# Retention and gated feed-forward over 32 sequences: GpSimd's order of states and weight casts, and half of the projection weights cast straight into the sum region for sequence 1

**Profile.** How to read it: one execution, slowest core, us unless ns; L and a number is a source line. 1 busy time by engine, 2 the same in 40 slices (tenths; PEclk the granted TensorE clock), 3 DMA queues, 4 the chain that set the end, 5 groups by cost and what they waited for, 6 DMA issues and landing times.

```text
span 3064.1 us, 49243 instructions; the slowest of 8 cores (3052.0 to 3064.1 us)
## 1 busy us (share of the span) xinstructions
PE 2962.5 (97%) x17222; PEld 1518.0 (50%) x17544; DVE 1453.8 (47%) x3208; ACT 473.7 (15%) x792; POOL 560.8 (18%) x755
## 2 busy tenths in 40 slices
PE   6988999899999999999999999999999999999999
PEld 4654444444466544444456654444445664444444
DVE  6874232224377643443547654435354765332323
ACT  2222111111022210010102220101011221010110
POOL 4441301112023130110103222201011324000000
PEclk9999999999999999999999999999999999999999
DMA  9999688989920158778680026796966013858676
GB/s 268 140 151 153 178 268 224 239 225 243 301 85 29 70 173 280 247 234 294 221 296 29 17 100 221 234 292 224 301 222 204 29 43 124 273 190 292 207 249 217
DMA packets 165516, 596.64 MB, mean 195 GB/s; under 512 B 63776, under 2 KB 64544, under 8 KB 110496
## 3 DMA queue, kind: packets, MB, share of 16 engines
q1 hardware_dynamic: 83232, 519.86, 51.7%
q0 software_dynamic: 74688, 58.94, 11.1%
q10 hardware_dynamic: 7360, 14.68, 2.4%
HBM read 572.25 MB, written 75.50 MB: 211 GB/s over the span
## 4 chain that ended last, share of the span: by engine, by line
PE 89%; DVE 5%; issue 4%; DMA 2%; POOL 1%; SPq 0%; DVEq 0%; POOLq 0%
PE pb L1115 41%; PE pb L1180 20%; PE pb L962 11%; PE pb L953 6%; PE pb L1150 5%; DMA sb_xt<-xq 2%; PE pb L1008 1%; PE pb L1024 1%; DVE sb_ut L711 1%; DVE sb_st L628 1%; PE pb L971 1%; PE pb L997 1%; PE pb L981 1%; DVE sb_xn L662 1%; DVE sb_ha L691 0%
## 5 line engine op out<-in xcount | busy, mean ns | idle before, releaser
L1115 PE MATMUL pb<-sb_xn,sb_ring 128*128 128x512 bf16 x6017 | 1328.2, 379 | 18.5 <-DVE sb_ha L856 11.2
L1115 PEld LDWEIGHTS pb<-sb_xn,sb_ring 128*128 128x128 bf16 x6144 | 600.6, 98 | 734.5 <-issue 17.1
L856 DVE SCALAR_TENSOR_TENSOR sb_ha<-pb,sb_silu 128x512 bf16<-128x512 f32 x384 | 265.4, 691 | 728.1 <-PE pb L1115 728.1
L608 ACT ACTIVATE sb_silu<-pb 128x512 f32<-128x512 f32 x384 | 229.2, 597 | 1617.5 <-PE pb L1115 1617.5
L1180 PE MATMUL pb<-sb_ring,sb_ha 128*128 128x512 bf16 x1225 | 288.4, 379 | 1.2
L1180 PE MATMUL pb<-sb_ring,sb_sums 128*128 128x512 bf16 x1225 | 272.4, 379 | 1.2
L473 POOL TENSOR_TENSOR sb_rt<-sb_ut,sb_gm 128x384 bf16<-128x384 f32 x128 | 127.9, 999 | 597.7 <-DVE sb_ut L711 586.1
L962 PE MATMUL pb<-sb_xn,sb_ring 128*128 128x512 bf16 x964 | 221.6, 382 | 9.5 <-issue 8.5
L962 PE MATMUL pb<-sb_xn,sb_sums 128*128 128x512 bf16 x960 | 218.8, 380 | 10.3 <-issue 10.2
L533 POOL DMA_DIRECT2D out<-sb_xt x48 | 26.3, 548 | 927.9 <-DVE sb_xt L785 857.2
L1180 PEld LDWEIGHTS pb<-sb_ring,sb_ha 128*128 128x128 bf16 x1248 | 122.1, 98 | 147.2
(11 more groups left out here) (107 smaller groups left out, 2397.0 us busy)
## 6 DMA issues: line engine op xcount, KB each, us to landing
sb_ring<-s_gu SPq DMA_DIRECT2D x192, 1024.0 KB, 7.5
sb_ring<-s_n SPq DMA_DIRECT2D x182, 1024.0 KB, 6.1
sb_xt<-xq SPq DMA_DIRECT2D x64, 512.0 KB, 10.8
sb_xt<-x SPq DMA_DIRECT2D x64, 512.0 KB, 10.4
out<-sb_xt POOLq DMA_DIRECT2D x60, 512.0 KB, 11.5
sb_ring<-s_d SPq DMA_DIRECT2D x24, 1024.0 KB, 7.6
s_gu<-wgu POOLq DMA_DIRECT2D x12, 1024.0 KB, 48.2
sb_ring<-s_a SPq DMA_DIRECT2D x9, 1024.0 KB, 6.9
```

The costliest lines, as they stand in the source:

```text
L608: e.activation(silu[fm % 2][:], pb[(2 * fm) % 3][:], AF.Silu, scale=INV127).then_inc(g_ev, 1)
L856: e.scalar_tensor_tensor(ha[:, 512 * fm:512 * (fm + 1)], pb[(2 * fm + 1) % 3][:], INV127 * INV127, silu[fm % 2][:], ALU.mult, ALU.mult).th ...
L1115: m = e.matmul(pb[tile % 3][:], wt[:, o:o + 128], xn_at(i, kc), start=kc == 0, stop=kc == 7)
```

**Timings so far.**

| | before |
|---|---|
| time, median of 3 runs | 3074.39 us |
| lowest, highest | 3067.56, 3229.45 us |
| the profiled execution's own time | 3065.93 us |
| span of its slowest core | 3064.1 us (cores 3052.0 to 3064.1) |
| TensorE (PE) busy | 2962.5 us, 97% |
| VectorE (DVE) busy | 1453.8 us, 47% |
| GpSimd (POOL) busy | 560.8 us, 18% |
| ScalarE (ACT) busy | 473.7 us, 15% |
| DMA queue q1 (loads) | 519.86 MB, 51.7% of 16 engines |
| DMA queue q0 (software, casts and stores) | 58.94 MB, 11.1% of 16 engines |

**Reference program.**

```python
x = L0_attn_x                       # (32, 2048, 1024) fp32, 16 heads of 64
xn = layernorm(x)
# retention: q, k, v = xn @ W.T, D[i, j] = gamma_h ** (i - j) for i >= j, else 0
y = (q @ k.T * D) @ v               # per head
y = groupnorm(y over tokens and head dim) * gn_w + gn_b
attn = y @ wo.T
# feed-forward, int32 weights times 1/127, hidden size 3072
h = silu(xn @ w_gate.T) * (xn @ w_up.T)
out = x + attn + h @ w_down.T
```

**Patch.** GpSimd's order within a step of sequence 0 changes: the state of the pair comes first, then the fp32 tile cast, then the casts of gate, up and down weights into scratch. At most 17 of these 20 are issued before step 14 and at most 18 before the last state; the rest follow it. The casts of the first half of the projection weights into s_a (6 of 12) move into blocks 1, 2 and 3, at given gate/up steps. The second half is no longer cast to s_a and loaded from there for sequence 1: late in block 3 six casts write it straight into `sums`, and SyncE stores it from there to s_a during the retention of sequence 1, for sequences 2 and 3. Waits on these casts (s_cast) and stores (a_st) are added.

```diff
--- before.py
+++ after.py
@@ -28,6 +28,7 @@
 SUM_ORDER = (0, 1, 2, 3, 4, 5, 6, 12, 7, 13, 8, 14, 9, 15, 10, 11)
 COMBINED = ((0, 2, 4), (1, 3, 5), (6, 7))
 N_AT = {q: n for n, q in enumerate((0, 2, 4, 1, 3, 5, 6, 7))}
+STAGE_A = {1: ((20, 0), (22, 1)), 2: ((18, 2), (20, 3), (22, 4)), 3: ((18, 5),)}
 LN_EPS = 1e-5
 GN_EPS = 1e-5
 INV127 = 1.0 / 127.0
@@ -171,6 +172,8 @@
         ring_in = [sem(f"ring_in{i}") for i in range(R)]
         raw_in = [sem(f"raw_in{i}") for i in range(12)]
         staged_a = sem("staged_a")
+        a_st = sem("a_st")
+        s_cast = [sem(f"s_cast{i}") for i in range(3)]
         last_st = sem("last_st")
         staged_gu = [sem(f"staged_gu{i}") for i in range(NW)]
         s_in = [sem(f"s_in{i}") for i in range(3)]
@@ -224,7 +227,10 @@
             return ring[slot_of[(kind, s, 0)]][:] if hf == 0 else sums[:, 4096 * i:4096 * (i + 1)]
 
         def proj_in(kind, s, hf):
-            return landed[(kind, s, 0)] if hf == 0 else (s_in[("v", "q", "k").index(kind)], 16 * s)
+            i = ("v", "q", "k").index(kind)
+            if hf == 0:
+                return landed[(kind, s, 0)]
+            return (s_cast[i], 32) if s == 1 else (s_in[i], 16 * (s - 1))
 
         def d_block(f, q, a, c):
 
@@ -351,13 +357,14 @@
                         e.wait_ge(n_st[1], 32 * 4)
                     src = dram["s_n"][b]
                 else:
-                    e.wait_ge(staged_a, 16 * 12)
+                    e.wait_ge(staged_a, 16 * 6)
                     src = dram["s_a"][("v", "q", "k").index(kind)]
                 e.dma_start(out=ring[i % R][:], in_=src).then_inc(ring_in[i % R], 16)
 
             def sums_load(s, kind):
 
                 e.wait_ge(d_pe, d_pe0(4 * s - 1) + (3, 12, 15)[kind])
+                e.wait_ge(a_st, 48)
                 e.dma_start(out=sums[:, 4096 * kind:4096 * (kind + 1)],
                             in_=dram["s_a"][3 + kind]).then_inc(s_in[kind], 16)
 
@@ -410,7 +417,12 @@
                 ring_load(i)
                 if loads[i][0] == "k":
                     for k in range(3):
-                        sums_load(loads[i][1], k)
+                        if loads[i][1] > 1:
+                            sums_load(loads[i][1], k)
+                if loads[i] == ("gu", 4, 0):
+                    for k in range(3):
+                        e.wait_ge(s_cast[k], 32)
+                        e.dma_start(out=dram["s_a"][3 + k], in_=sums[:, 4096 * k:4096 * (k + 1)]).then_inc(a_st, 16)
 
             for t, a, ch, step in ((0, 0, 1, 1), (1, 0, 1, 1), (0, 1, 0, 3), (1, 1, 0, 3),
                                    (0, 1, 1, 5), (1, 1, 1, 5), (0, 0, 0, 6), (1, 0, 0, 6)):
@@ -437,10 +449,17 @@
                             in_=src.rearrange("p (a n) -> a p n", a=4)).then_inc(done, 16)
 
             def stage_a(j):
-                hf, part, kind = j // 6, j // 3 % 2, j % 3
-                e.dma_start(out=dram["s_a"][3 * hf + kind][:, 2048 * part:2048 * (part + 1)].rearrange(
+                part, kind = divmod(j, 3)
+                e.dma_start(out=dram["s_a"][kind][:, 2048 * part:2048 * (part + 1)].rearrange(
                     "p (a n) -> a p n", a=2), in_=dram["wa"][j].rearrange("p (a n) -> a p n", a=2)
                     ).then_inc(staged_a, 16)
+
+            def cast_in(j):
+
+                part, kind = divmod(j - 6, 3)
+                o = 4096 * kind + 2048 * part
+                e.dma_start(out=sums[:, o:o + 2048].rearrange("p (a n) -> p a n", a=2),
+                            in_=dram["wa"][j].rearrange("p (a n) -> p a n", a=2)).then_inc(s_cast[kind], 16)
 
             def ln_scale(n):
                 e.wait_ge(ln_v, 23 * n + 23)
@@ -486,15 +505,15 @@
                 for u in range(NU):
                     c, g = divmod(u, 4)
                     n = a_ln_chunk(s, c)
+                    if u > 0:
+                        state(s, 2 * u - 2)
+                    if s == 0 and u < 3:
+                        cast(3 * u + 3)
                     if s == 0 and u >= 2:
 
-                        while 14 * staged < 20 * (u - 1):
+                        while 14 * staged < 20 * (u - 1) and staged < (17 if u < 14 else 18):
                             stage(staged)
                             staged += 1
-                    if s == 0 and u < 3:
-                        cast(3 * u + 3)
-                    if u > 0:
-                        state(s, 2 * u - 2)
                     if s == 0 and u < 3:
                         cast(3 * u + 4)
                     if n == 1 and g == 2:
@@ -512,6 +531,9 @@
                         ln_apply(n, 3)
                 state(s, NP - 2)
                 state(s, NP - 1)
+                while s == 0 and staged < NW + 8:
+                    stage(staged)
+                    staged += 1
                 e.wait_ge(gn_v, 17 * s + 14)
                 e.tensor_tensor(gs[:, 24:32], gs[:, 16:24], cst["mhalf"][:, 0:8], ALU.pow).then_inc(gn_p, 1)
                 e.wait_ge(gn_v, 17 * s + 17)
@@ -528,14 +550,20 @@
                         ln_scale(n)
                         for mt in range(4):
                             ln_apply(n, mt)
+                    for fm, j in STAGE_A.get(f, ()):
+                        e.wait_ge(h_ev, 24 * f + fm)
+                        stage_a(j)
+                    if f == NC4 - 1:
+                        e.wait_ge(d_pe, d_pe0(f) + 18)
+                        for kind in range(3):
+                            cast_in(6 + kind)
+                            cast_in(9 + kind)
                     for mt, step in ((2, 5), (3, 5), (0, 6), (1, 6)) if NCL <= f < NF - 1 else ():
                         e.wait_ge(d_ev, d_ev0(f) + 2 * step + mt % 2 + 1)
                         e.dma_start(out=dram["out"][f, mt], in_=xt[mt][:]).then_inc(out_st[mt], 16)
                     for mt in range(4) if f < NCL else ():
                         e.wait_ge(d_ev, d_ev0(f) + 2 * mt + 2)
                         e.dma_start(out=dram["out"][f, mt], in_=xt[mt][:]).then_inc(out_st[mt], 16)
-                    for j in range(6 * f - 6, 6 * f) if 1 <= f < 3 else ():
-                        stage_a(j)
             for mt in range(4):
                 e.wait_ge(out_st[mt], 16 * (NF - 1))
 
@@ -733,6 +761,8 @@
 
             def token_sums(f, j):
 
+                if f == NC4 and j == 0:
+                    e.wait_ge(a_st, 48)
                 if f == NCL and j == 0:
                     e.wait_ge(n_st[0], 16 * 4)
                     e.wait_ge(n_st[1], 32 * 4)
```

**Outcome.** Slower: a run takes 0.6% more time than it did.

| | before | after |
|---|---|---|
| median of 20 runs each, side by side | 3069.31 us | 3088.36 us |
| ratio after / before | | 1.006 (95% interval 1.0045 to 1.0076) |
| the profiled execution's own time | 3065.93 us | 3066.85 us |
| span by core | 3052.0 to 3064.1 us | 3044.9 to 3065.2 us |
| PE busy | 2962.5 us | 2964.3 us |

The kernel after is 0.6% slower, where 0.8% faster was forecast. Some executions of either kernel run with a whole die at a lower clock and take 3100 to 3640 us; ratios and ranges leave them out, and "undisturbed" means one of the others. The profiled execution is not a usual one. In 13 of the 16 executions that the ratio rests on, some pair of neighbouring cores has a mean granted clock of 0.990 or less, and those executions have a median of 3088.3 us. The three without took 3066.85, 3070.49 and 3072.25 us; the profile is the first of them.

The account below looks back on a forecast made before the run. TensorE, busy 97% of the span, was taken to bound the kernel, leaving only its idle and slow-clock time. Terms 15 + 5 + 2 + 14 - 12 = 24 us off about 3070 gave 3046 us, range 3022 to 3076.

Parts of the forecast that it names:

- a gain of 14 us: Feed-forward blocks 1 and 2: six projection casts remain, issued earlier, so x-load waits of 21.98 and 25.54 us shrink; 14 us back.
- The price of casting straight into the sum region: Start of sequence 1: six casts replace three plain loads while DMA is 0.99 busy, k's weights land late; cost 12 us.
- The states ahead of the casts: First retention stage: states no longer wait behind casts; 15 us of idle, 5 us of clock, 2 us from fp32 tile casts.
- forecast clock of the retention stage: 154 to 306 us: granted clock of 0.97 and 0.91 should rise with states first, estimated 5 us more.
- The strongest way to slower: Start of sequence 1: casts land late, k's weights near 900 us, 35 us and slow clock, block gains partial; 3082 us.

**Why the prediction was wrong.**

The prediction took 24 us off about 3070 us, for 3046 us and 0.8% faster; the kernel after measured 3088.36 us and 0.6% slower.

**Main cause: the six casts of the first half of the projection weights, moved into the gate/up steps of blocks 1, 2 and 3.** With these six left out (their loads read other scratch of the same size), and everything else of the change kept, the kernel took 3039.84 to 3044.14 us, 1.0% under the kernel before, and TensorE was busy 77.00 of 77, 76.00 of 76 and 70.00 of 70 us in the three stretches where the profile of the kernel after idles 9.3, 8.0 and 10.6 us. So the kernel without them is where the forecast of 3046 us was, and the three executions of the kernel after in which no pair of cores had a low mean clock took 3067 to 3072 us, 23 to 32 us more; the rest of the way to 3088 us goes with that clock (below). The prediction had booked this move as a gain of 14 us, because the chain before waited 21.98 and 25.54 us for x loads that ran beside six such casts each. That was the step that failed: it moved the casts away from the x loads without asking what they would then run beside. Instead of 14 us gained, about 12 us were lost: with GpSimd's order changed alone, and the casts left in their old place, the kernel took 3055 to 3060 us, against the same 3067 to 3072 us (on another chip, and with the casts into the sum region in it). Where they now stand, the combined down weights are stored to scratch, VectorE waits for those stores before it may combine the next tile, and the output stores and x loads come after VectorE. The 1792 KB store took 73.9 us with the casts and 32.3 us without (37.5 us in the kernel before), the output stores 33.9 and 9.9 us. The x load in the chain fell to 4.88 us, as the prediction wanted, and TensorE waited all the same.

**Why so few casts do so much.** They have two column halves outermost. The one of block 3, which runs without another, took 62.5 us for 512 KB: at its end, 46 packets kept 0.8 of one engine busy over 10 us. The Trainium skill, "DMA: Bandwidth & Descriptors", section "Why a DMA increments its semaphore by 16 and not by 1", says that a transfer runs on the largest number of engines, up to 16, that divides the slowest dimension of both access patterns; by that rule it would be two here. The trace agrees: over the whole of this cast at most two of its packets are in flight for over 99% of the time. With the 128 rows outermost, up to 16 are, the same cast lands in 12.3 us, the 1792 KB store took 44.7 us instead of 73.9, and the kernel took 3059.70 us, a ratio of 0.996 to the kernel before against 1.006. Not all of this 1% is the shape: the 1.006 has executions with a low pair in it. Between executions without one the shape gave back some 13 us, and leaving the six casts out altogether 15 us more (0.990), which is the price of their bytes beside those stores; both are differences between chips. A small mean DMA share (0.73 and 0.60) in a stretch that waits for DMA was the sign. Put together behind the output stores of block 1, in their old shape, the same six gave 3052.53 us: one stall instead of three. That a few engines fall behind and every transfer spread over all 16 waits for them fits these times; which engine served which packet, the traces do not show.

**The price of casting straight into the sum region, booked at 12 us, was not seen.** The kernel without the other six casts kept all the direct ones and its slowest core idled nothing in 800 to 870 us, at a DMA share of 1.01 and 0.67. With the direct ones taken away and the others kept, the slowest core still idled 5.5 us in 800 to 835 us, and the kernel took 3066 to 3067 us in the two times that it has, level with 3067 to 3072 us. The wait at the start of sequence 1 comes from the last of the moved casts: it was issued at 753.7 us and landed at 816.2, and the three loads of sequence 1's first projection weights, which wait for it, were issued together at 816.4 to 817.3 us; the last of them took 20.86 us.

**The states ahead of the casts, booked at 22 us, gave 17.** With GpSimd's order changed alone the kernel took 3054.89 to 3060.22 us, 0.9945 of the kernel before; idle time in 154 to 306 us fell from 20.8 to 5.5 us and the clock rose from 0.97 and 0.91 to 0.98 and 1.00. The mechanism was right, and the size nearly. That the down weights of block 0 then come up to 7.8 us late on some cores was not foreseen.

**What the forecast clock of the retention stage left out.** In a usual execution of the kernel after, 3092.33 us, six of eight cores had a granted clock of about 0.8 in 100 to 160 us, before any moved cast and so not by their doing, and on the slowest TensorE was busy 97% of that time. In its profile at 3066.85 us that stretch ran at 1.00 with 3.6 us idle. Of the 16 executions behind the median of 3088 us, 13 have such a low mean clock on some pair of cores, against 3067 to 3072 us for the other three; so the last 18 us or so of the outcome go with the clock, though one of the 13 took only 3071.78 us. The kernel before can have mean clocks of 0.987 to 0.989 on four cores and take 3064.33 us. That the waits for the casts hid the low clock there, so that the new order has nothing to gain in such an execution, fits the DMA share, 0.83 at the low clock and 0.96 at the full one in 100 to 160 us; it was argued from these rows and not tried on its own. Nor is it shown why the clock was low on that many pairs of cores in the 20 runs and on few in the kernels with parts of the change.

The strongest way to slower that the prediction named was that the direct casts land late at the start of sequence 1. A wait did occur there in the profile (for the projection weights in the ring), but by the cast of block 3 and not by the direct ones.

**To carry to other kernels.**

When a background transfer is moved away from one victim, list what it will run beside at its new place, down to the stores whose landing lets another engine go on; a queue of waits can grow longer than the one that was removed. Look at how few DMA engines a transfer occupies: put the rows outermost, and take a low mean DMA share in a stretch that waits for DMA as the sign of a few lagging engines, not of spare room. And where a stage stops being bound by transfers, its time may begin to follow TensorE's clock, so the gain of one good execution is not that of the median.

**What the runs showed of the hardware.**

A cast of 512 KB in memory took 57.5 to 62.5 us from issue to landing on the eight cores with two halves outermost, and 9.3 to 12.9 us with 128 rows outermost, in the same place of a kernel that is otherwise the same. With two such casts in flight, transfers of other queues landed late as well: 1792 KB in 73.9 us, 44.7 us with the rows outermost and 32.3 us without the casts.

The granted clock fell on neighbouring cores together: 0.81 on cores 0 and 1, 2 and 3, 4 and 5 in 100 to 160 us of one execution, and 1.00 on 6 and 7 in the same stretch, though 4 to 7 are one die. On core 0 TensorE had been busy 37.81 of the first 60 us, at a clock of 1.00, and 33.99 of the next 40, at 0.87; the clock was back at 0.97 in 230 to 306 us, after 130 us of unbroken work at 0.81. What lowers it is open.
